# Output projection in f32 with the bias as a first matmul, in place of an f16 split and accumulating bias transfers

## The edit

The in-loop projection uses f32 operands: GpSimd copies the heads of a pair of row tiles into a buffer of its own (`ost`), TensorE transposes from there, ScalarE evicts the transpose whole in f32, and TensorE makes four f32 matmuls. VectorE's step for the low part is gone, and so is the scaled f16 split of W_out. The transposes stand at the end of the unit's first quad and no longer in its middle. The bias is split into three f16 parts once, on three partitions, and a matmul against ones opens the accumulation in PSUM; it stands in the first quad of each unit, after its scores, and after the transposes for the late tiles. The eight accumulating transfers, and VectorE's wait for them, are gone.

```diff
-            def bias_to_rows(n):
-                row = b_out.rearrange("(a t d) -> a t d", a=1, t=1)
-                pool.wait_ge(s["z_ready"], n + 1)
-                pool.dma_start(xs[:, 2 * n:2 * n + 2, :], row.to_broadcast([P, 2, D]), accum_op=ALU.add).then_inc(s["bias_in"], 16)
...
+            def copy_heads(b):
+                wait(pool, "ot_ps", b)
+                g.tensor_copy(ost, att[:, bass.ds(b * 2, 2), :]).then_inc(s["ost_ready"], 1)
...
-            split_wout()
+            def split_bias():
+                pool.wait_ge(s["w_rest"], 64)
+                step = Chain(pool, s["bias_step"], 0)
+                step(g.tensor_copy(bparts[:, 0, :], bout[:, 0, :]))
+                step(g.tensor_tensor(bout[:, 1, :], bout[:, 0, :], bparts[:, 0, :], ALU.subtract))
...
+                g.tensor_copy(bparts[:, 2, :], bparts[:, 3, :]).then_inc(s["bias_ready"], 1)
+            split_bias()
             with pool.Fori(0, NCH - 1) as c:
                 for hp in range(HP):
                     b = c * HP + hp
+                    if hp == 0:
+                        pool.wait_ge(s["heads_done"], c * HP + HP)
+                    copy_heads(b)
                     prep_scale(b)
...
             def add_attention(b):
                 dve.wait_ge(s["y_ps"], b + 1)
-                e.scalar_tensor_tensor(out=pair_of_tiles(b), in0=rows_bank(b)[1].rearrange("p (t d) -> p t d", t=2), scalar=1.0 / WOUT_SCALE, in1=pair_of_tiles(b),
-                                       op0=ALU.mult, op1=ALU.add).then_inc(s["x1_ready"], 1)
-
-            def heads_low(b):
-                dve.wait_ge(s["ot_high"], b + 1)
-                settle(b)
-                e.tensor_tensor(ot16[:, 1, :], rows_bank(b)[0], ot16[:, 0, :], ALU.subtract).then_inc(s["ot_ready"], 1)
+                e.tensor_tensor(pair_of_tiles(b), rows_bank(b)[1].rearrange("p (t d) -> p t d", t=2), pair_of_tiles(b), ALU.add).then_inc(s["x1_ready"], 1)
...
-                remainder(first + 1, 0)
-                heads_low(b)
-                for j in range(1, QUAD):
-                    remainder(first + 1, j)
+                remainders(first + 1)
                 add_attention(b)
...
-                dve.wait_ge(s["bias_in"], 16 * XP)
...
-            def heads_high(b):
+            def heads_t(b):
                 act.wait_ge(s["ot_ps"], b + 1)
-                a_.activation(ot16[:, 0, :], rows_bank(b)[0], ACT.Copy).then_inc(s["ot_high"], 1)
+                a_.activation(ot.rearrange("p t k c -> p (t k c)"), rows_bank(b)[0], ACT.Copy).then_inc(s["ot_ready"], 1)
...
                 exponentials(first, 0)
-                heads_high(b)
-                exponentials(first + 1, 1)
+                for j in range(QUAD):
+                    exponential(first + 1, 1, j)
+                    if j == 1:
+                        heads_t(b)
...
             def transpose_heads(b):
-                pe.wait_ge(s["heads_done"], (b // HP + 1) * HP)
+                pe.wait_ge(s["ost_ready"], b + 1)
                 wait(pe, "xd_ready", b)
...
+            def bias_first(b):
+                t_.matmul(rows_bank(b)[1], one16[0:3, :], bparts[:, 2:4, :].rearrange("p a d -> p (a d)"), start=True, stop=False, skip_group_check=True)
 
             def out_project(b):
                 pe.wait_ge(s["ot_ready"], b + 1)
-                wait(pe, "x1_ready", b)
-                for t in range(2):
-                    n = 0
+                for t in range(2):
                     for k in range(KD):
-                        at_ = (t * KD + k) * P
-                        for h_, w_ in ((0, 0), (0, 1), (1, 0)):
-                            last = t_.matmul(rows_bank(b)[1][:, t * D:(t + 1) * D], ot16[:, h_, at_:at_ + P], wout16[:, w_, k, :], start=(n == 0), stop=(n == 5))
-                            n += 1
+                        last = t_.matmul(rows_bank(b)[1][:, t * D:(t + 1) * D], ot[:, t, k, :], wout[:, k, :], start=False, stop=(t == 1 and k == KD - 1), skip_group_check=True)
                 last.then_inc(s["y_ps"], 1)
...
                     score(c, hp, n, 3, shifted)
+                    if ahead is not None:
+                        wait(pe, "x1_ready", ahead)
+                        bias_first(ahead)
                     if first:
                         wait(pe, "heads_done", unit)
...
+                        quad(c, hp, b + HP, base, 0, True, None, shifted, ahead=b)
                         pe.wait_ge(s["wt_ready"], 4)
-                        quad(c, hp, b + HP, base, 0, True, None, shifted, (transpose_heads, b))
+                        transpose_heads(b)
                         quad(c, hp, b + HP, base + 1, 1, False, None, shifted, (out_project, b))
```

More of the change, by code:

```diff
@@ L38 @@
 SHRINK = 1.0 - 0.75 / 256.0
-WOUT_SCALE = 64.0
 WAKE = 52
@@ L143, in xattn_ffn @@
         ones = sb("ones", [P, P], F32)
-        wout16 = sb("wout16", [P, 2, KD, D], F16)
+        bout = sb("bout", [3, 2, D], F32)
+        bparts = sb("bparts", [3, 4, D], F16)
         lng = sb("lng", [P, 2, 2, KD], F32)
@@ L200, in xattn_ffn @@
         lnrow = cbuf[0:4 * KD, 0:P]
+        ost = cbuf[:, 0:2 * D].rearrange("p (t d) -> p t d", t=2)
         ot = cbuf[:, 2 * D:4 * D].rearrange("p (t k c) -> p t k c", t=2, k=KD)
-        ot16 = cbuf[:, 2 * D:4 * D].bitcast(F16).rearrange("p (w n) -> p w n", w=2)
         probf = prob[:, :, :, :].rearrange("p k e c -> p (k e c)")
@@ L237, in xattn_ffn @@
             wmean_ready wround_ready wq_ready wt_ps wt_ready out_ready rec_step
-            heads_done ot_ps ot_high ot_ready y_ps wout_step wout_ready bias_in x1_ready prep_step rstd2_step
+            heads_done ost_ready ot_ps ot_ready y_ps bias_step bias_ready x1_ready prep_step rstd2_step
             rstd2_ready dq_ready xd_ps xd_ready h_ps edge_ps center_ready left_ready taps_done edge_step edge_done
@@ L394, in _ @@
                 sp.dma_start(cb[:, :], conv_b.rearrange("(j p) -> p j", p=P)).then_inc(s["w_rest"], 16)
+                sp.dma_start(bout[:, 0, :], b_out.rearrange("(a d) -> a d", a=1).to_broadcast([3, D])).then_inc(s["w_rest"], 16)
                 for n in range(CFULL):
@@ L515, in turn @@
                     norm_scale(i + 4, a)
-                if e == "latent":
-                    bias_to_rows(i)
                 if d:
@@ L544, in scale_back @@
                 g.tensor_tensor(fu[:, 3, t:t + 1], fu[:, 1, t:t + 1], wmean[:, 1:2], ALU.mult).then_inc(s["scale_back"], 1)
[L546 to L552, removed]
-            split_wout()
+            def split_bias():
[3 more added lines that the diff above has]
+                step(g.tensor_tensor(bout[:, 1, :], bout[:, 0, :], bparts[:, 0, :], ALU.subtract))
+                step(g.tensor_copy(bparts[:, 1, :], bout[:, 1, :]))
+                step(g.tensor_tensor(bout[:, 0, :], bout[:, 1, :], bparts[:, 1, :], ALU.subtract))
+                step(g.tensor_copy(bparts[:, 2, :], bout[:, 0, :]))
+                for i in range(3):
+                    last = g.tensor_scalar(bparts[:, i, :], bparts[:, i, :], ident[0:3, i:i + 1], None, ALU.mult)
+                step(last)
+                step(g.tensor_tensor(bparts[:, 0, :], bparts[:, 0, :], bparts[:, 1, :], ALU.add))
+                step(g.tensor_tensor(bparts[:, 3, :], bparts[:, 0, :], bparts[:, 2, :], ALU.add))
+                g.tensor_copy(bparts[:, 2, :], bparts[:, 3, :]).then_inc(s["bias_ready"], 1)
+            split_bias()
             with pool.Fori(0, NCH - 1) as c:
@@ L733, in weights_mean @@
                 e.reciprocal(wmean[:, 2:4], wmean[:, 0:2]).then_inc(s["wmean_ready"], 2)
-                dve.wait_ge(s["w_rest"], 48)
+                dve.wait_ge(s["w_rest"], 64)
                 e.tensor_scalar(cw[:, :, :], cw[:, :, :], wmean[:, 0:1], None, ALU.mult)
@@ L1606, in transpose_heads @@
                     for k in range(KD):
-                        last = t_.transpose(rows_bank(b)[0][:, (t * KD + k) * P:(t * KD + k + 1) * P], att[:, b * 2 + t, k * P:(k + 1) * P], ident[:, :])
+                        last = t_.transpose(rows_bank(b)[0][:, (t * KD + k) * P:(t * KD + k + 1) * P], ost[:, t, k * P:(k + 1) * P], ident[:, :])
                 last.then_inc(s["ot_ps"], 1)
+            def bias_first(b):
+                t_.matmul(rows_bank(b)[1], one16[0:3, :], bparts[:, 2:4, :].rearrange("p a d -> p (a d)"), start=True, stop=False, skip_group_check=True)
             def out_project(b):
                 pe.wait_ge(s["ot_ready"], b + 1)
-                wait(pe, "x1_ready", b)
                 for t in range(2):
-                    n = 0
                     for k in range(KD):
-                        at_ = (t * KD + k) * P
-                        for h_, w_ in ((0, 0), (0, 1), (1, 0)):
-                            last = t_.matmul(rows_bank(b)[1][:, t * D:(t + 1) * D], ot16[:, h_, at_:at_ + P], wout16[:, w_, k, :], start=(n == 0), stop=(n == 5))
-                            n += 1
```

(11 more changed lines are left out.)

## What the kernel has to compute

```python
def _L0_xattn_ref(x, latents, mask, ...):      # x: context (1, 1601, 256); latents: (1, 2048, 256)
    xn = layernorm(x, ln_x_g, ln_x_b)
    ln = layernorm(latents, ln_l_g, ln_l_b)
    q = ln @ W_q
    kv = jnp.concatenate([xn @ W_kv, ln @ W_kv], axis=1)
    ...                                        # 4 heads of 64, rmsnorm of q and k, masked softmax
    out = jnp.einsum('bhij,bhjd->bhid', attn, v)
    out = out.transpose(0, 2, 1, 3).reshape(b, nl, INNER)
    return out @ W_out + b_out                 # W_out 256x256, b_out 256

x = x + _L0_xattn_ref(ctx_1024, _layernorm(x, axis=-1), mask_BxS2_bk0, ...)
x = x + _L0_ffn_ref(_layernorm(x, axis=-1), ...)   # two quantized linear layers around a depthwise convolution
return x
```

## Where the time went without the edit

| | |
|---|---|
| Median of three runs | 435.22 us (434.61 to 435.3) |
| The profiled execution's own time | 434.61 us |
| Its span in the profile | 432.8 us |
| TensorE busy | 404.0 us (93%) |
| VectorE busy | 376.7 us (87%) |
| ScalarE busy | 313.9 us (73%) |
| GpSimd busy | 81.8 us (19%) |
| Chain that ended last | PE 49%, DVE 28%, ACT 16%, issue 3%, DMA 2% |
| Granted TensorE clock over the span | 0.995 |

### One profiled run, no edit

The page is one execution under the profiler, slowest core; times in us unless marked ns, Lnnn a source line. Parts: engine busy times, 40 slices in busy tenths (PEclk is TensorE's granted clock), DMA queues, the critical chain, the costliest instruction groups (busy, mean ns, idle before and its releaser), DMA issues.

```text
span 432.8 us, 13955 instructions
## 1 busy us (share of the span) xinstructions
PE 404.0 (93%) x5983; PEld 277.2 (64%) x5983; DVE 376.7 (87%) x604; ACT 313.9 (73%) x368; POOL 81.8 (19%) x109
## 2 busy tenths in 40 slices
PE   6999997899999999999999999999999977999894
PEld 5666674566666676676666666666676735676573
DVE  5789987977887899799799799799799899999993
ACT  2466777589979766766767767766766688999974
POOL 3287775500000020020020020020020010221200
PEclk9999999999999999999999999999999998999999
DMA  7825323711111111111111211211111000001002
GB/s 227 219 25 107 54 41 43 231 53 64 52 39 64 39 44 57 51 39 63 51 39 50 64 39 38 64 50 39 40 38 39 2 0 2 2 26 48 27 27 79
DMA packets 28688, 24.63 MB, mean 57 GB/s; under 512 B 6278, under 2 KB 28367, under 8 KB 28623
## 3 DMA queue, kind: packets, MB, share of 16 engines
q1 hardware_dynamic: 26106, 21.59, 15.6%
q0 software_dynamic: 2176, 2.10, 3.7%
q10 hardware_dynamic: 340, 0.01, 0.0%
HBM read 9.00 MB, written 2.10 MB: 26 GB/s over the span
## 4 chain that ended last, share of the span: by engine, by line
PE 49%; DVE 28%; ACT 16%; issue 3%; DMA 2%; ACTq 0%; DVEq 0%; SPq 0%
DVE arena L719 17%; PE sc L1714 10%; ACT arena L1302 5%; PE heads L1731 5%; PE heads L1732 4%; PE heads L1733 4%; PE heads L1537 4%; PE sc L1549 3%; ACT qq L1389 3%; PE sc L1814 2%; PE by L1618 2%; ACT qq L1397 2%; PE bx L1549 2%; PE by L1549 2%; ACT kk L1367 1%
## 5 line engine op out<-in xcount | busy, mean ns | idle before, releaser
L719 DVE SCALAR_TENSOR_TENSOR arena<-arena 128x1024 bf16<-128x1024 f32 x160 | 190.9, 1221 | 29.4 <-ACT arena L1302 28.2
L1302 ACT ACTIVATE arena<-sc,kb 128x1024 f32<-128x1024 f32 x160 | 169.9, 1115 | 60.9 <-PE sc L1714 60.7
L1731 PEld LDWEIGHTS heads<-v,arena 128*128 128x128 bf16 x1280 | 117.1, 97 | 41.3 <-issue 27.2
L1731 PE MATMUL heads<-v,arena 128*128 128x65 f16 x1280 | 129.8, 194 | 4.7 <-DVE arena L719 4.3
L1732 PE MATMUL heads<-v,arena 128*128 128x64 f16 x1280 | 128.9, 195 | 0.0
L1733 PE MATMUL heads<-v,arena 128*128 128x65 f16 x1280 | 128.4, 192 | 0.0
L1714 PE MATMUL sc<-qs,kst 64*128 64x512 f16 x960 | 118.0, 378 | 2.4 <-DVE kk L661 1.5
L1732 PEld LDWEIGHTS heads<-v,arena 128*128 128x128 bf16 x1280 | 118.7, 97 | 0.1
L1733 PEld LDWEIGHTS heads<-v,arena 128*128 128x128 bf16 x1280 | 118.8, 99 | 0.0
L1714 PEld LDWEIGHTS sc<-qs,kst 64*128 64x128 f16 x960 | 40.1, 94 | 47.7 <-issue 4.3
L528 POOL TENSOR_SCALAR frs<-fmv 128x2 f32<-128x2 f32 x8 | 8.0, 997 | 250.6 <-DVE fmv L793 250.6
(11 more groups left out here) (209 smaller groups left out, 582.7 us busy)
## 6 DMA issues: line engine op xcount, KB each, us to landing
kst<-kk SPq DMA_DIRECT2D x80, 128.0 KB, 2.0
xs<-in_x SPq DMA_DIRECT2D x8, 256.0 KB, 5.1
xs<-in_L_xattn_b_out POOLq DMA_DIRECT2D x8, 256.0 KB, 5.8
qs<-qq SPq DMA_DIRECT2D x16, 128.0 KB, 2.5
out<-cbuf SPq DMA_DIRECT2D x7, 256.0 KB, 2.1
xs<-in_ctx SPq DMA_DIRECT2D x6, 256.0 KB, 5.7
xs<-in_L_ffn_w SPq DMA_DIRECT2D x1, 1024.0 KB, 6.8
cbuf<-in_L_ffn_w SPq DMA_DIRECT2D x1, 1024.0 KB, 9.1
```

The costliest lines, as they stand in the source:

```text
L719: e.scalar_tensor_tensor(out=rest[:, j, :, :], in0=prob[:, j, :, :], scalar=SHRINK, in1=probh[:, j, :, :], op0=ALU.mult, op1=ALU.subtract) ...
L1302: a_.activation(prob[:, j, :, :], sc[(j + 1) % 2][:, :, :], ACT.Exp, bias=kb[:, bass.ds(i * QUAD + j, 1)]).then_inc(exp_done[j], 1)
L1731: t_.matmul(o, hi, row[:, 0:OW], start=first and sub == 0, stop=False, skip_group_check=True)
```

## Forecast, written ahead of the run

The prediction took a chain changing engine inside six units to set the end, on TensorE during the projection and VectorE's remainders around it. Sum: 435.2 + 2.5 + some 0.3 for late bias matmuls and imperfect hiding = 438.0 us, range 435.8 to 439.8.

## Timing with the edit

Change in run time: +0.6%.

The changed kernel took 437.18 us (median of ten runs, 436.56 to 438.87); the kernel before took 434.88 us in the ten runs beside it. The ratio is 1.006, with a 95% interval of 1.0039 to 1.0081. The profiled execution has a span of 435.6 us, where before had 432.8 us.

The account below looks back on a forecast made before the run.

Parts of the forecast that it names:

- The projection's price: In each of six loop units, four f32 matmuls replace twelve f16 ones on TensorE's chain: 0.42 us more each, 2.5 us in all.
- the late projection's 1.73 us: The late projection already has the f32 form; its 1.73 us until the next matmul was set against the f16 piece's 1.31 us.
- VectorE's saving: Dropping the low half frees 0.68 us a unit on VectorE, but VectorE stands idle 0.62 us there, so only idle time.
- The rival outcome, 433.6 us: VectorE's 0.68 us a unit, 4.1 us in all, shortens the chain against TensorE's 2.5 us; chance of faster 0.14.
- The bias matmul is hidden in the loop: The 512-column bias matmul, put at 0.23 us, stands where TensorE waits for VectorE's 1.14 us remainder; taken as hidden.
- For the two late pairs 0.3 us: After the loop, some 0.3 us allowed for the bias matmuls of the two late tiles and imperfect hiding.
- The step that failed: the copy: GpSimd's copy of the heads in the loop is made well before the transposes need it; no cost given.
- removed transfers: The eight accumulating bias transfers end before the loop, beside a projection stage with its chain on TensorE; given nothing.

## Review

### Why the prediction was right

**The forecast and the cause.** The forecast was slower, 438.0 us in a range of 435.8 to 439.8; the measurement is 437.18 us. The main cause of the outcome is the form of the projection: four f32 matmuls take 1.81 us on TensorE's part of the chain, where twelve f16 matmuls took 1.31 us. The kernel before with the f32 projection alone has units of 33.63 us in place of 33.13 us (201.77 us for six, 198.77 us before) and took 436.22 us, 1.0046 times the 434.15 us of the kernel before in the same rounds (1.002 to 1.0072). The changed kernel with the f16 products put back has units shorter by the same 0.50 us.

**The projection's price.** The prediction took 0.42 us a unit and 2.5 us in all, from the late projection's 1.73 us. Measured were 0.50 us and 3.0 us: in the loop the eight records last 1.81 us. The mechanism held, the term was 0.5 us too small. The f16 form runs 12 x 256 = 3,072 columns in 1.31 us, 0.43 ns each, and the f32 form 4 x 256 = 1,024 columns in 1.81 us, 1.77 ns each, 4.1 times as much. The Trainium skill, FP8 and Floating Point Precision, in the section TensorE Precision Notes, says that true fp32 makes four passes through the array; the trace agrees, with this 4.1. By that count the f32 form makes sixteen passes and the f16 form twelve, 1.33 times as many; the pieces measured 1.38 times as long. So three f16 products beat one f32 product here.

**VectorE's saving buys nothing.** The prediction gave no worth to the 0.68 us a unit of the dropped low half. That is right: with the f32 projection alone, VectorE has new idle time in the same stretch, 0.62 us before a pair of remainders and 0.52 us before the residual sum, and the unit is longer by the whole 0.50 us of TensorE. The rival outcome, 433.6 us, needed this saving to show.

**The bias matmul is hidden in the loop.** The prediction put it where TensorE would wait for VectorE's remainder and counted it as free. Right, although it is longer than the 0.23 us that the prediction gave it and the chain of the changed kernel shows it as a piece of 0.32 us: with the six in-loop bias matmuls left out the units took 202.92 us, the same to the hundredth, and the chain merely changed over to VectorE. For the two late pairs 0.3 us had been allowed; from the division of the last heads to the second late residual sum it is 8.27 us before (341.53 to 349.80) and 8.50 us after (345.62 to 354.12), 0.23 us more.

**The step that failed: the copy.** The prediction said that GpSimd's copy is made well before the transposes need it, and gave it no cost. The first half is true, the second is not. In the first unit of each chunk GpSimd makes two copies. The copy for the second unit of a chunk is made during the first, and it stands beside one of VectorE's remainders just where the chain is on VectorE. That remainder takes 1.61 us in place of 1.23 us, three times in the run, 0.38 x 3 = 1.1 us. With the transposes reading the heads directly and no copy made, all units last 33.63 us and the six are 1.18 us shorter. The copy for the first unit itself collides as well: it begins 0.29 us into a remainder and lasts 1.40 us in place of 0.60 us, and the group of three remainders takes 3.90 us in place of 3.48 us. But there the chain is on TensorE, VectorE's next idle time shrinks from 0.64 to 0.23 us, and by the traces nothing is lost; no run leaves out one copy alone. The Trainium skill, SBUF — State Buffer, in the section Who interferes with whom, says that a VectorE instruction with two SBUF inputs contends with a GpSimd instruction that reads SBUF. The remainder has two SBUF inputs and the copy reads SBUF, and by this rule the trace agrees that they slow each other. GpSimd's small operations on 128x2 elements, which read SBUF too, show no such loss: a pair of remainders beside them takes the same 2.36 us as elsewhere.

**What hid the miss.** That the forecast time was missed by less than 1 us is in part luck. The six units grew by 4.15 us, more than the 2.8 us predicted for the whole kernel, and the time by 2.3 us against the 434.88 us measured beside it, or 3.0 us against the 434.15 us of the later rounds. In the profiled executions the rest came back after the units: from the division of the last heads to the end it is 91.27 us before and 89.98 us after. The prediction had no term for that. In this last part TensorE's clock is granted at half, 1.2 in place of 2.4 GHz, for a while in each of the two traces, after a stretch in which TensorE stood idle for part of the time. The windows of the kernel before (us, and among the columns TensorE's busy time and its granted clock, PEclk):

```profile
359.00:360.00 1.00, 0.00 (x0) 0.00 (x0) 1.00 (x4) 1.00 (x2) 0.00 (x0) 1.00 0.00 0
360.00:361.00 1.00, 0.89 (x3) 0.37 (x4) 1.00 (x4) 1.00 (x3) 0.00 (x0) 0.75 0.00 0
361.00:362.00 1.00, 1.00 (x22) 0.72 (x21) 0.96 (x3) 1.00 (x2) 0.00 (x0) 0.50 0.06 16
362.00:363.00 1.00, 1.00 (x25) 1.00 (x23) 1.00 (x2) 0.07 (x1) 0.00 (x0) 0.50 0.00 0
```

And those of the kernel after:

```profile
360.00:361.00 1.00, 0.96 (x3) 0.14 (x2) 1.00 (x5) 1.00 (x3) 0.00 (x0) 0.50 0.00 0
361.00:362.00 1.00, 1.00 (x3) 0.29 (x2) 1.00 (x5) 1.00 (x3) 0.00 (x0) 0.50 0.00 0
362.00:363.00 1.00, 1.00 (x7) 0.50 (x6) 1.00 (x2) 1.00 (x3) 0.00 (x0) 0.50 0.00 0
363.00:364.00 1.00, 0.41 (x6) 0.24 (x3) 1.00 (x4) 1.00 (x2) 0.00 (x0) 0.93 0.00 0
```

Before, the slow stretch falls on the matmuls for the edges of the convolution and the transposes of the late rows while ScalarE has nothing to do (0.07 us busy from 362 to 363 us): they are on the chain of waits, and the eviction behind them waits 1.30 us for TensorE.

```profile
361.63 0.83 PE heads L1836 x32
362.46 0.88 PE heads L1897 x8
...
363.37 1.09 ACT L1315 ACTIVATE arena<-heads 128x512 f16<-128x512 f16 x2 [1.30 <-PE heads L1897]
```

After, it begins at about the same time from the start of the span, while the work is 4.3 us later, so it falls on earlier work, on matmuls beside which VectorE and ScalarE are both busy throughout, and the chain stays on VectorE. The same eviction waits 0.41 us:

```profile
366.80 1.10 ACT L1309 ACTIVATE arena<-heads 128x512 f16<-128x512 f16 x2 [0.41 <-PE heads L1896]
```

That accounts for 0.9 us: ScalarE's eviction that follows the last of these transposes starts at 363.37 us before and at 366.80 us after, 3.4 us later, when the work ahead of it, as the rounding in late rows (355.14 and 359.46 us), had been 4.3 us later. From that rounding to this eviction it is 8.23 us before and 7.34 us after.

The kernel before with the f32 projection alone, which keeps the bias transfers, has full clock in its profiled execution up to 430 us; there it is 7.34 us too, and the execution spends 89.34 us after the units. In the changed kernel without the in-loop bias matmuls the clock is at half from 360 to 363 us, and again it is 7.34 us (360.56 to 367.90 us). In the changed kernel without the copies the clock is at half from 359 to 366 us, over the transposes, and it is 8.58 us (357.57 to 366.15 us). So the slow stretch cost the kernel before 0.9 us and the changed kernel nothing at this place; the other 0.4 us of the 1.3 us are not explained. The shorter last part is not owed to the removed transfers, as a kernel that keeps them has it as well.

The removed transfers themselves show no gain ahead of the loop either: the second unit's heads are divided at 142.76 us before and at 142.70 us after, and in the four other profiled kernels between 141.99 and 144.49 us, the latest being the one that keeps the transfers. Whether the placement of the slow stretch favours the changed kernel in most executions, or only in the profiled one, is not settled by one trace of each kernel. The granted clock over the whole span was 0.999 or more in 11 of 27 executions of the changed kernel (median 436.70 us, the others 437.67 us) and in 3 of 27 of the kernel before (431.90 us, the others 434.16 us), so the changed kernel lost less time at half clock; where in the work its slow stretches fell, these figures don't say.

### What to carry to other kernels

Price a change of number format by the passes it takes in the busiest place, not by the number of matmuls: here three f16 products of two halves cost TensorE 1.31 us where one f32 product costs 1.81 us, and the instructions that make the halves sat on an engine with idle time. A piece on the chain of waits is a cost only if nothing else would end at the same time; look at what the other engine does beside it, or leave it out and see whether the period moves. When work goes to GpSimd, ask not only when its result is needed but which VectorE instruction runs beside it, and whether the chain is on VectorE at that moment; where single executions scatter by 2 us and more, the period of a repeated unit in the trace settles what the whole time can't.

### What the hardware showed that had not been expected

In these traces a GpSimd copy of 128x512 f32 and a VectorE remainder delayed each other, and the one that began first kept its length. The copy that began 0.07 us ahead of a remainder lasted 0.60 us, and the remainder 1.61 us in place of 1.23 us. The copy that began 0.29 us into a remainder lasted 1.40 us; that remainder kept its 1.22 us, and the next one took 1.63 us. Each time VectorE lost about 0.4 us. GpSimd's operations on 128x2 elements, 1.25 and 1.45 us long beside remainders, made none of them longer (2.36 us for two, with and without). A bias matmul of 512 columns, summed over three partitions, was a piece of 0.32 us on the chain, and leaving six of them out left the units at 202.92 us. An f32 matmul of 256 columns took 1.81 / 4 = 0.45 us of TensorE in the loop, and 1.74 / 4 = 0.43 us in the late projection. TensorE's granted clock from 356 to 366 us differed between profiled executions of nearly the same kernel, 1.00 of full speed with the f32 projection alone, 0.67 without the copy and 0.70 with the f16 products put back, and the part after the units took 89.34, 90.47 and 91.81 us in them.
